# A graph layer on one core: other tiles for the agg blocks and for the first x blocks

**Trace summary.** How to read it: one execution, slowest core, us unless ns; L and a number is a source line. 1 busy time by engine, 2 the same in 40 slices (tenths; PEclk the granted TensorE clock), 3 DMA queues, 4 the chain that set the end, 5 groups by cost and what they waited for, 6 DMA issues and landing times.

```text
span 914.4 us, 17574 instructions
## 1 busy us (share of the span) xinstructions
PE 739.2 (81%) x5359; PEld 647.4 (71%) x5359; DVE 637.8 (70%) x2053; ACT 520.3 (57%) x988; POOL 670.9 (73%) x478
## 2 busy tenths in 40 slices
PE   1648999969989979979999929756877888769985
PEld 1227888857878868757777729656877787769985
DVE  8997777747767766757766617534577777749976
ACT  2334655526545535635656428534677777749984
POOL 7777777777788888888887877776819998554540
PEclk9979999989999989989999969988999999979998
DMA  6987999967345444655569489999999999999997
GB/s 164 319 295 307 394 407 405 353 254 287 105 68 69 68 62 44 98 72 69 76 125 324 60 232 332 355 359 357 416 418 419 419 419 419 420 410 419 419 420 304
DMA packets 102006, 250.61 MB, mean 274 GB/s; under 512 B 19226, under 2 KB 48361, under 8 KB 95678
## 3 DMA queue, kind: packets, MB, share of 16 engines
q1 hardware_dynamic: 67454, 224.34, 63.5%
q0 software_dynamic: 34496, 25.72, 18.4%
HBM read 132.80 MB, written 117.20 MB: 273 GB/s over the span
## 4 chain that ended last, share of the span: by engine, by line
PE 32%; DMA 24%; POOL 20%; issue 10%; ACT 7%; DVE 4%; SPq 2%; ACTq 0%; DVEq 0%; POOLq 0%
DMA agg_in_sb<-agg 21%; POOL rows_io L524 16%; PE bank L701 12%; PE bank L839 5%; PE bank L750 4%; POOL agg L536 4%; PE bank L738 3%; DMA agg<-rows_io,agg_idx 3%; ACT work_sb L611 2%; PE ps_mask L701 2%; PE bank L688 2%; ACT work_sb L585 1%; ACT work_sb L589 1%; PE bank L727 1%; PE bank L698 1%
## 5 line engine op out<-in xcount | busy, mean ns | idle before, releaser
L536 POOL DMA_INDIRECT agg<-rows_io,agg_idx x196 | 304.7, 1554 | 71.1 <-issue 53.7
L524 POOL DMA_INDIRECT rows_io<-in_x_dram,dst_idx x196 | 194.8, 994 | 61.3 <-issue 59.5
L1196 DVE SCALAR_TENSOR_TENSOR act<-act,bank 128x512 f32<-128x512 f32 x196 | 134.7, 687 | 126.1 <-ACT act L664 121.7
L659 ACT ACTIVATE act<-bank,ln 128x512 f32<-128x512 f32 x196 | 134.8, 688 | 120.3 <-PE bank L839 117.0
L839 PE MATMUL bank<-ident,agg_in_sb 128*128 128x128 f32 x784 | 125.7, 285 | 80.1 <-DMA agg_in_sb<-agg 80.1
L701 PE MATMUL bank<-wo,act 128*128 128x128 f32 x1176 | 159.9, 280 | 0.2 <-DVE act L1196 0.2
L839 PEld LDWEIGHTS bank<-ident,agg_in_sb 128*128 128x128 f32 x784 | 94.6, 147 | 89.0 <-DMA agg_in_sb<-agg 69.5
L547 POOL TENSOR_TENSOR rows_io<-rows_io,bo_rows 128x1024 f32<-128x1024 f32 x48 | 112.5, 2377 | 56.2 <-DMA rows_io<-in_x_dram 55.8
L701 PEld LDWEIGHTS bank<-wo,act 128*128 128x128 f32 x1176 | 151.0, 197 | 2.5 <-issue 0.4
L664 ACT ACTIVATE act<-act,half 128x512 f32<-128x512 f32 x196 | 139.5, 712 | 0.0
L727 PE MATMUL bank<-work_sb 128*128 128x512 f32 (+3 forms) x392 | 118.1, 445 | 0.4 <-DVE work_sb L1028 0.4
(11 more groups left out here) (163 smaller groups left out, 1178.1 us busy)
## 6 DMA issues: line engine op xcount, KB each, us to landing
agg<-agg_in_sb SPq DMA_DIRECT2D x49, 1024.0 KB
agg_in_sb<-agg SPq DMA_DIRECT2D x98, 512.0 KB, 14.9
rows_io<-in_x_dram SPq DMA_DIRECT2D x64, 512.0 KB, 15.0
out_dram<-rows_io SPq DMA_DIRECT2D x64, 512.0 KB, 14.4
edge_sb<-src_padded SPq DMA_DIRECT2D x49, 256.0 KB, 3.7
edge_sb<-in_x_dram SPq DMA_DIRECT2D x21, 512.0 KB, 13.5
out_dram<-edge_sb SPq DMA_DIRECT2D x20, 512.0 KB, 13.6
work_sb<-in_x_dram SPq DMA_DIRECT2D x10, 512.0 KB, 15.2
```

Of the source, the lines that this page charges most:

```text
L524: gp.indirect_dma_start(rows_io[:, t * D : (t + 1) * D], None, x[:, :], bass.IndirectOffsetOnAxis(dst_idx[:, t : t + 1], 0)).then_inc(gath ...
L536: gp.indirect_dma_start(agg[:, :], bass.IndirectOffsetOnAxis(agg_idx[:, t : t + 1], 0), rows_io[:, t * D : (t + 1) * D], None, compute_op= ...
L659: act.activation(act2[u % RING][:, :], ps_z2[u % RING][:, :], ACT.Exp, bias=ln2[:, :]).then_inc(exp2, 1)
L1196: dve.scalar_tensor_tensor(act2[k][:, :], act2[k][:, :], LOG_CAP, ps_z2[k][:, :], ALU.min, ALU.max).then_inc(act2_sb, 1)
```

**Old kernel.**

| | before |
|---|---|
| time, median of 3 | 914.98 us |
| profiled execution: its own time | 916.2 us |
| its span | 914.4 us |
| mean granted TensorE clock | 0.943 |
| busy: PE, DVE, ACT, POOL | 81%, 70%, 57%, 73% |
| HBM read, written | 132.80 MB, 117.20 MB |
| agg reads; x loads; stores (512 KB each) | 98; 98; 98 |

**Computes.**

```python
h = relu(layernorm(x))                       # x: (100000, 128) float32
Wij = (ssp(f_ij @ W_f1 + b_f1) @ W_f2 + b_f2) * rcut[:, None]    # per edge, ssp = softplus - log 2
x_ij = (h @ W_in2f)[idx_j] * Wij             # idx_j = dst
agg = segment_sum(x_ij, idx_i, 100000)       # idx_i = src
out = x + ssp(agg @ W_o1 + b_o1) @ W_o2 + b_o2
```

**Modification.** The roles of two groups of tiles are exchanged. The agg blocks now come into `edge_sb`, the features and source numbers of the edges, which are spent with the last message. The former agg tiles, now `clear_sb`, are the source of the zeroing stores early in the kernel; they and `spare_sb` hold x blocks 0 to 7, asked for from chunk step 32 of SyncE's loop on, one a step. x blocks 8 to 23 come over the first 16 row pairs, 24 to 28 into `work_sb`. Two x blocks instead of four are asked for just ahead of the first agg read. The last row pairs are asked for four blocks apart (blocks 8, 12, 16 and 20 for the last four; before at 13, 17, 21 and 25), and the late x loads are held to the order of the semaphores.

```diff
-XEDGE = 7
 XWORK = 5
 XSPARE = 1
-XSLOTS = XROWS + XEDGE + XWORK + XSPARE
+XEARLY = ASLOTS + XSPARE
+XSLOTS = XROWS + XEARLY + XWORK
+X_MORE = XEARLY + XWORK
+X_FROM = 32
 XFIRST = 16
-X_AHEAD = 4
-XLATER = XFIRST + XEDGE + XWORK + XSPARE + 4
-XSTEP = 4
+X_AHEAD = 2
+PAIR_BLOCKS = 4
...
-        x_more = [spare_sb[:, k * BLOCK : (k + 1) * BLOCK] for k in range(XSPARE)]
-        x_more += [edge_sb[:, k * BLOCK : (k + 1) * BLOCK] for k in range(XEDGE)]
-        x_more += [work_sb[:, k * BLOCK : (k + 1) * BLOCK] for k in range(XWORK)]
-        x_sb = x_rows[0:XFIRST] + x_more + x_rows[XFIRST:]
+        x_early = [clear_sb[:, k, :] for k in range(ASLOTS)]
+        x_early += [spare_sb[:, k * BLOCK : (k + 1) * BLOCK] for k in range(XSPARE)]
+        x_work = [work_sb[:, k * BLOCK : (k + 1) * BLOCK] for k in range(XWORK)]
+        x_sb = x_early + x_rows[0:XFIRST] + x_work + x_rows[XFIRST:]
+        agg_in_sb = [edge_sb[:, k * BLOCK : (k + 1) * BLOCK] for k in range(ASLOTS)]
...
             for n in range(NATURAL - 1, CHUNKS):
                 next_src(n)
+                if n == X_FROM:
+                    sp.wait_ge(s_zero, 16 * (ZBLOCKS + 1))
+                if X_FROM <= n < X_FROM + XEARLY:
+                    load_x(n - X_FROM, n - X_FROM)
                 if n > NATURAL:
                     load_feats(n - 1)
             load_feats(CHUNKS - 1)
...
-            for m in range(XFIRST):
-                load_x_over_rows(m, m)
+            for m in range(XEARLY, XEARLY + XFIRST):
+                load_x_over_rows(m, m - XEARLY)
             sp.wait_ge(fT_sb, CHUNKS)
             sp.wait_ge(onward_sb, CHUNKS)
             sp.wait_ge(sum_ps, CHUNKS)
-            waiting = list(range(XFIRST, XSLOTS))
+            waiting = list(range(XEARLY + XFIRST, XSLOTS))
...
-                refill(refills(m))
-                if waiting and (waiting[0] < XLATER or m % XSTEP == 1):
+                refill(min(refills(m), waiting[0] + FLIGHTS - XSLOTS) if waiting else refills(m))
+                if waiting and m >= PAIR_BLOCKS * (waiting[0] - X_MORE - CUT_CHUNKS[0] // 2):
                     fill_next()
```

More of the change, by code:

```diff
@@ L104, in gnn_layer @@
         rows_io = sb("rows_io", [P, TILES * D])
-        agg_in_sb = sb("agg_in_sb", [P, ASLOTS, BLOCK])
+        clear_sb = sb("clear_sb", [P, ASLOTS, BLOCK])
         edge_sb = sb("edge_sb", [P, CHUNKS * TPC * RBF + GROUP * CHUNK])
@@ L215, in gnn_layer @@
         b1_rows = g
[L216 to L220, removed]
+        none_sent = clear_sb[:, 0:2, :]
+        pair_mask = clear_sb[:, 2, 0:CHUNK]
+        dump_i = clear_sb[:, 3, 0:TPC].bitcast(I32)
+        lin_i = clear_sb[:, 3, P : P + TPC].bitcast(I32)
+        iota_i = clear_sb[:, 4, 0:CHUNK].bitcast(I32)
         bank = [ps(f"bank{k}") for k in range(7)]
@@ L364, in _ @@
             dump = agg[DUMP : DUMP + CHUNK + P, :].rearrange("(p r) d -> p (r d)", p=P)
-            sp.dma_start(dump, agg_in_sb[:, 0, 0 : CHUNK + P]).then_inc(s_zero, 16)
+            sp.dma_start(dump, clear_sb[:, 0, 0 : CHUNK + P]).then_inc(s_zero, 16)
             for n in range(PART):
@@ L397, in _ @@
                     clear(zb)
[L398 to L403, removed]
             def load_x(m, k):
@@ L408, in load_x @@
                 sp.dma_start(x_sb[k], block_rows(x, m)).then_inc(x_in[m % FLIGHTS], 16)
+            sp.wait_ge(s_moved, 16)
+            for n in range(NATURAL - 1, CHUNKS):
+                next_src(n)
+                if n == X_FROM:
+                    sp.wait_ge(s_zero, 16 * (ZBLOCKS + 1))
+                if X_FROM <= n < X_FROM + XEARLY:
+                    load_x(n - X_FROM, n - X_FROM)
+                if n > NATURAL:
+                    load_feats(n - 1)
+            load_feats(CHUNKS - 1)
             def load_agg(m, k):
-                sp.dma_start(agg_in_sb[:, k, :], block_rows(agg, m)).then_inc(agg_in[k], 16)
+                sp.dma_start(agg_in_sb[k], block_rows(agg, m)).then_inc(agg_in[k], 16)
             def load_x_over_rows(m, pair):
@@ L423, in _ @@
             sp.wait_ge(sum_ps, CHUNKS)
-            waiting = list(range(XFIRST, XSLOTS))
+            waiting = list(range(XEARLY + XFIRST, XSLOTS))
             def fill_next():
                 m = waiting.pop(0)
-                if m < XFIRST + len(x_more):
+                if m < X_MORE + XFIRST:
                     load_x(m, m)
                 else:
-                    load_x_over_rows(m, m - len(x_more))
+                    load_x_over_rows(m, m - X_MORE)
             for _ in range(X_AHEAD):
@@ L474, in more_agg @@
                     asked += 1
-            sp.wait_ge(s_zero, 16 * (ZBLOCKS + 1))
             sp.wait_ge(s_need, 1)
@@ L838, in transpose_agg @@
                     at = (u % 2 * TPC + j) * D
-                    tr = pe.transpose(ps_z2[u % RING][:, j * P : (j + 1) * P], agg_in_sb[:, slot, at : at + D], ident[:, :])
+                    tr = pe.transpose(ps_z2[u % RING][:, j * P : (j + 1) * P], agg_in_sb[slot][:, at : at + D], ident[:, :])
                 tr.then_inc(z2_ps, 1)
```

**Estimate beforehand.** Scatter-add bounds the kernel to about 539 us, then DMA transfers; six x blocks moved ahead save 7.5 to 8.8 us, less 0.5 to 1 us for stalls: 914.98 - 7.2 gives 907.8 us, 8 times in 10 between 903.5 and 912.5.

**Outcome.** The kernel now needs 0.72% less time.

The changed kernel takes 908.12 us (median of 5, 906.52 to 909.69); the kernel before, on the same chip, took 914.68 us (914.14 to 915.27). The ratio is 0.9928, with a 95% interval of 0.9914 to 0.9943: 6.6 us less, between 5.2 and 7.9 us by the interval. The profiled execution took 908.12 us, its span is 906.3 us. The profiled execution of before took 916.2 us (span 914.4), 1.5 us over its median, so the two spans differ by 8.1 us, more than the medians do; the times are compared by the ratio, the traces only for where the difference lies.

The account below looks back on a forecast made before the run.

Parts of the forecast that it names:

- up to 539 us the scatter-add on GpSimd decides, and behind it the transfers: Whole kernel: scatter chain limits until the first agg read at 539.30 us; then transfers, at 416 to 420 GB/s from 640 us.
- 20 x blocks are ahead of it before and 26 after: Ahead of the first agg read: before, 16 over rows plus 4; after, 8 during messages, 16 over rows, 2 ahead.
- the stretch from 360 to 440 us: During the messages: engines moved only 69 to 89 GB/s, part of the room claimed for eight 512 KB loads.
- SyncE's wait of 24.0 us for the last messages: Before the output stage: SyncE has nothing to send for 24.0 us, part of the room claimed for eight loads.
- a scatter's pace of 1.86 us, with four in flight: Scatter-add during the early x loads: 1.86 us an issue, four in flight, should hide the latency the loads add.
- six blocks are worth 7.5 us at 419 GB/s, or 8.8 us at 359 GB/s: Output stage: 6 blocks of 0.524 MB, 3.15 MB, leave the full stretch, saving 7.5 us or 8.8 us by rate.
- 0.5 to 1 us is lost at the earlier row pairs: Output stage, blocks 8, 12, 16 and 20: stalls of the new order, with scatters ending near 630 us, cost 0.5 to 1 us.
- The 7.2 us taken off in the forecast: Whole kernel: net saving subtracted from 914.98 us to give 907.8 us.
- at the worst, SyncE stands 10 us or more at a pair and the loads hold the scatters up: Row pairs and scatters: stores and agg reads queue behind SyncE, gain used up, 917 us; chance of slower 0.08.

**Why the prediction was right.**

The main cause: in the output stage the DMA engines are the limit, and six x blocks more, 3.15 MB, are asked for before that stage begins. From 539 us on the kernel before moved 146.9 MB and the changed one 143.8 MB, at the same rates (418 and 419 GB/s between 640 and 880 us), and the time fell by 6.6 us, 914.68 to 908.12. The other kernels bear it out. The last two columns are of single profiled executions: when the first agg read starts, and from there to the end of the span.

| kernel | x blocks ahead of the first agg read | time, ratio to before (interval) | first agg read, us | from it to the end, us |
|---|---|---|---|---|
| before | 20 | 1 | 539.3 | 375.1 |
| tiles exchanged alone | 20 | 0.9996 (0.9985 to 1.0008) | 538.6 | 374.5 |
| four loads during the messages, not eight | 22 | 0.9986 (0.9971 to 1.0001) | 538.5 | 372.3 |
| the change | 26 | 0.9928 (0.9914 to 0.9943) | 539.7 | 366.6 |
| the change, last row pairs at the old blocks | 26 | 0.9922 (0.9897 to 0.9946) | 539.3 | 366.9 |
| four more loads just ahead of the first agg read | 30 | 0.988 (0.9863 to 0.9896) | 540.1 | 362.0 |

- That up to 539 us the scatter-add on GpSimd decides, and behind it the transfers: right. With 26 blocks ahead instead of 20 the first agg read stood where it was, and with four more loads right in front of it, it came only 0.4 us later than in the changed kernel.
- That 20 x blocks are ahead of it before and 26 after: right, counted in both traces. The prediction found room for the eight early ones in the stretch from 360 to 440 us and in SyncE's wait of 24.0 us for the last messages. They went out between 319.5 and 387.9 us, where before 44 to 98 GB/s were moved; none lay in SyncE's wait, which carried 57 GB/s before and after. The room was there, but the wait was no part of it.
- That a scatter's pace of 1.86 us, with four in flight, hides what the early loads cost: right within what single executions can tell. Between 300 and 400 us GpSimd waited 2.0 us for scatters in the changed kernel and 0.6 us in the kernel before. The first agg read came 0.37 us later, but two kernels with 20 blocks ahead differ there by 0.7 us.
- That six blocks are worth 7.5 us at 419 GB/s, or 8.8 us at 359 GB/s: right in mechanism, and the lower figure is the one that fits. The stretch from 539 to 640 us moved as much as before (344 and 346 GB/s), so what is saved comes off at the full rate. The time fell by 6.6 us, with 5.2 to 7.9 us inside the interval, so 7.5 us is not excluded and 8.8 us, taken whole, is. Over the ten blocks between 20 and 30 ahead the fall is 1.2% of 914.7 us, 11.0 us (9.5 to 12.5), or 1.1 us a block, against 1.25 us by the division. From the first agg read to the end it is 12.5 to 13.1 us for the ten, 1.25 to 1.31 us a block. The rest went into a first agg read that came 0.8 to 1.5 us later; as two kernels alike in this differ there by 0.7 us, it is likely and not shown that the added loads are the reason.
- That 0.5 to 1 us is lost at the earlier row pairs: this term has no support, and is not refuted either. SyncE waited for no scatter between 540 and 640 us in the changed kernel. With the pairs asked for at the old blocks 13, 17, 21 and 25 the kernel took 907.51 us, 0.6 us less, where the interval of its ratio is 4.5 us wide. So the closeness of 907.8 to 908.12 us is in part luck. The 7.2 us taken off in the forecast also follow from neither price: 7.5 less 0.5 to 1 is 6.5 to 7.0, and 8.8 less the same is 7.8 to 8.3.
- That, at the worst, SyncE stands 10 us or more at a pair and the loads hold the scatters up, which gives 917 us: neither half came. With four more loads ahead SyncE did stand at scatters for 9.7 us in all between 540 and 640 us, 2.8 us at most at a time, and that kernel was the fastest, 904.06 us.

The Trainium skill says in DMA: Bandwidth & Descriptors, section "Issuing engines are not separate DMA queues", that transfers started by different engines end up on the same 16 DMA engines and interleave there. The traces agree: with six x loads issued by SyncE from 526.7 to 530.0 us, a scatter issued by GpSimd among them took 7.71 us to land, where the last one ahead of the first agg read took 3.35 us.

**What to carry to other kernels.**

Where a late stage runs at the full transfer rate, add up its bytes, and look for loads that do not depend on what its start waits for (here the first agg read on the scatters, the gate); each one moved ahead of the gate gave 1.1 us per 512 KB here, as long as there was a tile to hold it. Look for that tile among those whose last use lies early: exchanging it with one that is spent late cost nothing that could be measured here (ratio 0.9996). And when loads go in front of a chain of small transfers, judge the price by when the gate opens (0.4 us later with four more loads), not by the worst latency that is seen on the way (7.71 us).

**What the runs showed of the hardware.**

- The DMA engines are shown as full in both parts of the output stage, and yet moved 356 to 361 GB/s while the accumulating scatter ran beside the block transfers (share 1.11 in the windows of before) and 416 to 420 GB/s once it had ended (share 1.03), but for one slice of 410 and the last. A busy share alone does not give the rate. The Trainium skill gives 435 GB/s as the fabric ceiling in DMA: Bandwidth & Descriptors, "Specifications"; the most that the slices and windows shown here reach is 420 GB/s, 3% below it.
- Between the last row load (about 504 us) and the last message (about 527 us) the engines moved 57 GB/s before and after alike. No run of this study filled that gap.
